# A graph-attention and mixture-of-experts kernel: ScalarE stages the scores, copies the nodes' rows and writes the running maxima back

**Profiler page.** One profiled execution on the slowest core, in us unless ns is written; L12 is line 12 of the kernel. 1 busy time (PEld: TensorE's weight loads), 2 busy tenths in 40 slices (PEclk: granted clock), 3 DMA queues, 4 the chain that ended last, 5 costly groups with the idle time before them and its releaser, 6 DMA issues. The chain is left out here.

```text
span 2263.1 us, 53804 instructions
## 1 busy us (share of the span) xinstructions
PE 1699.5 (75%) x15576; PEld 1518.5 (67%) x15576; DVE 1762.0 (78%) x5235; ACT 922.8 (41%) x1962; POOL 1176.2 (52%) x1182
## 2 busy tenths in 40 slices
PE   0192787787777878777787857378989889987898
PEld 0071666666666667666666646278989889887898
DVE  8772888888888888888888886777677776777775
ACT  0023665656555656565556525222212222222222
POOL 0126777776666666666666000125454555455554
PEclk9995888988898888887888965589999999999999
DMA  6323444444443444444434051524333342334322
GB/s 150 22 104 103 113 112 113 113 114 100 100 103 98 101 100 103 100 101 99 103 95 104 3 180 60 151 89 125 90 116 106 103 128 77 103 103 133 122 86 49
DMA packets 236460, 230.52 MB, mean 102 GB/s; under 512 B 139946, under 2 KB 195393, under 8 KB 236222
## 3 DMA queue, kind: packets, MB, share of 16 engines
q0 software_dynamic: 53760, 148.33, 23.9%
q1 hardware_dynamic: 143582, 79.21, 12.9%
q10 hardware_dynamic: 38912, 0.50, 1.0%
HBM read 194.80 MB, written 35.79 MB: 102 GB/s over the span
## 5 line engine op out<-in xcount | busy, mean ns | idle before, releaser
L753 POOL DMA_INDIRECT big<-table,edge_src x784 | 741.6, 946 | 328.3 <-issue 230.7
L822 PE MATMUL sum_ps<-wrow,onehot 128*128 128x260 f32 x1952 | 592.5, 456 | 227.0 <-DVE wrow L927 226.9
L822 PEld LDWEIGHTS sum_ps<-wrow,onehot 128*128 128x128 f32 x1952 | 421.8, 227 | 310.0 <-issue 178.7
L768 ACT ACTIVATE dist<-iota_row,minus 128x128 bf16<-128x128 f32 x976 | 291.7, 387 | 370.5 <-DVE minus L958 361.6
L1640 ACT ACTIVATE hid<-hid_ps,prm_sb 128x256 f32<-128x256 f32 x448 | 187.9, 470 | 601.5 <-PE hid_ps L1652 571.9
L927 DVE SCALAR_TENSOR_TENSOR wrow<-weight_ps,big 128x1040 f32<-128x1040 f32 x244 | 300.4, 1232 | 32.2 <-issue 27.2
L1650 PE MATMUL hid_ps<-xe_top,w_top 128*128 128x256 f32 x896 | 258.2, 288 | 39.7 <-DVE w_rest L1561 25.8
L1596 POOL DMA_INDIRECT xin<-xr,from_row x112 | 148.4, 1325 | 262.1 <-POOLq L1082 216.5
L1650 PE MATMUL y_ps<-w_top,hid_top 128*128 128x256 f32 x896 | 262.8, 293 | 2.9 <-DVE hid_rest L1561 2.9
L1651 PE MATMUL y_ps<-w_top,hid_rest 128*128 128x256 f32 x896 | 257.4, 287 | 0.0
L1652 PE MATMUL y_ps<-w_rest,hid_top 128*128 128x256 f32 x896 | 257.2, 287 | 0.0
(11 more groups left out here) (256 smaller groups left out, 2847.4 us busy)
## 6 DMA issues: line engine op xcount, KB each, us to landing
big<-in_L_ffn_W SPq DMA_DIRECT2D x32, 1024.0 KB, 8.1
big<-table,edge_src POOLq DMA_INDIRECT x784
b_sb<-in_L_ffn_b SPq DMA_DIRECT2D x56, 128.0 KB
big<-in_x SPq DMA_DIRECT2D x9, 768.0 KB, 12.3
table<-hx SPq DMA_DIRECT2D x24, 264.0 KB, 2.2
xr<-xn SPq DMA_DIRECT2D x6, 903.0 KB
big<-in_x SPq DMA_DIRECT2D x6, 896.0 KB, 10.3
out_x<-big SPq DMA_DIRECT2D x6, 896.0 KB
```

Source lines behind the costliest of these rows:

```text
L753: pool.indirect_dma_start(chunks_in[:, c % PLACES_IN, t, :], None, table, bass.IndirectOffsetOnAxis(ap=src_all[:, c, t:t + 1].bitcast(U32) ...
L768: last = nc.scalar.activation(dist[:, j, t, :], iota_row[:, :], ACT.Abs, bias=minus[:, b, j, t:t + 1])
L822: last = nc.tensor.matmul(sum_ps[:, j % 2, 0:ROW], onehot[:, b, j, t, :], wrow[:, j, t, :, :].rearrange("p h c -> p (h c)"), start=(t == 0 ...
```

**Timings so far.**

- time, median of 3 runs: 2258.98 us (2256.4 to 2259.49)
- profiled execution: 2264.81 us, span 2263.1 us
- busy: PE, DVE, ACT, POOL: 75%, 78%, 41%, 52%
- VectorE, the copies of six periods (700 to 800 us): `dm` x24; `known` x24; `a_s` x20; `cur` (line 987) x6: 4.9 us; 3.7 us and 4.0 us idle before; 3.2 us and 1.8 us idle before; 1.1 us
- ScalarE, the rest of its work in one period (700 to 716 us): lines 773, 781, 790, 809: 2.00, 1.89, 1.94 (after 1.17 us of waiting for TensorE), 0.24 us
- ScalarE, idle before line 768 for VectorE's `minus`, 240 to 1180 us: 290.1 us in 51 waits
- VectorE waiting for the gathers before `a_s`, 150 to 1240 us: 31.3 us in 7 waits, the longest 20.6 us
- TensorE waiting before line 1650 for split weights (line 1561), 1400 to 2263 us: 25.8 us in 13 waits

**Computes.**

```python
# graph attention, 4 heads of 64, on the normalised x
h = (x @ W).reshape(N, HEADS, HEAD_DIM)
e = leaky_relu(a_src[src] + a_dst[dst], 0.2)     # one score per edge and head
m = segment_max(e, dst)
e = exp(e - m[dst])
out = segment_sum((e / segment_sum(e, dst)[dst])[:, :, None] * h[src], dst) + bias
x = x + out
# mixture of 8 experts, the top 2 per row, on the normalised x
h = gelu(einsum('end,edh->enh', xn * ln_g + ln_b, W1) + b1)
y = einsum('enh,ehd->end', h, W2) + b2
x = x + (weights * y_of_the_top_2).sum()
```

**Change tried.** ScalarE takes three jobs of VectorE in each period: the copies of the scores (`stage_scores`), the copies of the nodes' rows and maxima (`recall_nodes`, now at the end of ScalarE's period), and the writing back of the maxima (`keep_maxima`, four copies of which each waits for the one before). `cur` becomes a view of `known`, so that one copy goes away. VectorE makes `minus` at the head of its period and loads its registers later.

The diff also reaches the experts: the parameters have a semaphore of their own and are loaded once the activations of the slot two before are done, not its output; `b2` is awaited where it is added and the transposes no longer wait for either; and `take_y` goes between the splits of W1 and W2.

```diff
...
-            LINKS = 17
+            LINKS = 15
...
-            known = sb("known", [P, HS, D8])
-            cur = sb("cur", [P, HS, D8])
+            known = sb("known", [P, HS, D8 + H])
+            cur = known[:, :, 0:D8]
+            old_max = known[:, :, D8:]
...
             def _(act):
+                win_regs = [act.alloc_register(f"recall_win{j}") for j in range(HS)]
+                pos_regs = [act.alloc_register(f"stage_place{j}") for j in range(HS)]
+
+                def stage_scores(g, b):
+
+                    act.load(pos_regs, ring_i[0:1, bass.ds(HS * g, HS)])
+                    need = act.value_load(await_i[0:1, bass.ds(HS * g + HS - 1, 1)], min_val=1, max_val=CHUNKS)
+                    act.wait_ge(chunks_ready, need)
+                    act.sem_inc(chunks_seen, 1)
+                    mine = [act.snap(reg, min_val=0, max_val=PLACES_IN - 1) for reg in pos_regs]
+                    for j in range(HS):
+                        last = nc.scalar.activation(a_s[:, b, :, j, :],
+                                                    chunks_in[:, bass.ds(mine[j], 1), :, ROW:].rearrange("p o t h -> p (o t) h"),
+                                                    ACT.Copy)
+                    last.then_inc(a_s_staged, 1)
+
+                def recall_nodes(g):
+
+                    act.load(win_regs, win_i[0:1, bass.ds(HS * g, HS)])
+                    mine = [act.snap(reg, min_val=0, max_val=NW) for reg in win_regs]
+                    for j in range(HS):
+                        last = nc.scalar.activation(known[:, j, :].rearrange("p (a h) -> p a h", h=H)[:, 0:3:2, :],
+                                                    dm[:, bass.ds(mine[j], 1), :].rearrange("p o (a h) -> p (o a) h", h=H), ACT.Copy)
+                    last.then_inc(recalled, 1)
+
+                def keep_maxima(g):
+
+                    act.wait_ge(cur_made, g + 1)
+                    mine = [act.snap(reg, min_val=0, max_val=NW) for reg in win_regs]
+                    for j in range(HS):
+                        nc.scalar.activation(dm[:, bass.ds(mine[j], 1), H:].rearrange("p o c -> p (o c)"), highest[:, :, j],
+                                             ACT.Copy).then_inc(kept, 1)
+                        act.wait_ge(kept, HS * g + j + 1)
+
...
                 def period(k, m):
                     marks, maxima, sums = stages(k)
                     if marks:
+                        stage_scores(k + 2, m % 2)
                         mark_edges(k + 2, m % 2)
...
                         nc.scalar.activation(wgt, score[:, :, :, :], ACT.Exp).then_inc(weights_made, 1)
+                        keep_maxima(k + 1)
+                    if marks:
+                        recall_nodes(k + 2)
...
-                def find_maxima(g, mine, link):
+                def find_maxima(g, link):
...
                     dve.wait_ge(win_made, g + 1)
+                    dve.wait_ge(recalled, g + 1)
...
                     nc.vector.tensor_copy(cur[:, :, H:].rearrange(by_head), highest[:, :, :])
-                    keep(0)
                     link(nc.vector.tensor_tensor(old[:, :, 1:], highest[:, :, 0:HS - 1], resets[:, :, 1:], ALU.add))
                     nc.vector.tensor_copy(cur16[:, :, 0, :], cur[:, :, :])
-                    keep(1)
...
                     nc.vector.tensor_tensor(shrink_x[:, :, :], best[:, :, :], highest[:, :, :], ALU.subtract).then_inc(shrink_in, 1)
-                    keep(2)
                     link(nc.vector.tensor_tensor(cur_r[:, :, :], cur[:, :, :], cur16[:, :, 0, :], ALU.subtract))
-                    nc.vector.tensor_copy(cur16[:, :, 1, :], cur_r[:, :, :])
-                    link(keep(3))
+                    link(nc.vector.tensor_copy(cur16[:, :, 1, :], cur_r[:, :, :]))
...
+                    if marks:
+                        offset_windows(k + 2, (m + 2) % TURN)
                     if sums:
                         weight_rows(k, 0, held[0])
-                    if marks:
-                        stage_scores(k + 2, (m + 2) % TURN)
-                    if sums:
                         weight_rows(k, 1, held[1])
...
                     if marks:
+                        load_steps(k + 2, (m + 2) % TURN)
                         take_segments(k + 2, (m + 2) % RING, link)
                     if maxima:
                         find_scores(k + 1, (m + 1) % 2, link)
-                    if marks:
-                        recall_nodes(k + 2, (m + 2) % TURN, link)
...
                     if not new:
+                        sp.wait_ge(gelu_done, FC * q - FC)
+                    sp.dma_start(prm_sb[:, b, :], prm[bass.ds(mine, 1)].rearrange("o p c -> p (o c)")).then_inc(prm_loaded[b], 16)
+                    if not new:
                         sp.wait_ge(y_taken, q - 1)
-                    sp.dma_start(prm_sb[:, b, :], prm[bass.ds(mine, 1)].rearrange("o p c -> p (o c)")).then_inc(prm_loaded[b], 16)
-                    sp.dma_start(b2_sb[:, b, :], b2[bass.ds(mine, 1)].rearrange("o d -> (o d)").partition_broadcast(P)).then_inc(prm_loaded[b], 16)
+                    sp.dma_start(b2_sb[:, b, :], b2[bass.ds(mine, 1)].rearrange("o d -> (o d)").partition_broadcast(P)).then_inc(b2_loaded[b], 16)
...
                 def transpose(q, i, b):
-                    pe.wait_ge(prm_loaded[b], 32 * (i + 1))
                     pe.wait_ge(x_gathered[b], 32 * (i + 1))
...
                     dve.wait_ge(xT_made, q + 1)
+                    dve.wait_ge(prm_loaded[b], 16 * (i + 1))
...
                         cut_rest(nc.vector, w1_rest[:, b, :, :], w1_raw[:, :, :], w1_top[:, b, :, :]).then_inc(w1_split[b], 1)
+                        between()
                         dve.wait_ge(w2_loaded[b], 16 * (i + 1))
...
                     dve.wait_ge(y_made, q + 1)
+                    dve.wait_ge(b2_loaded[b], 16 * (i + 1))
...
```

More of the change, by code:

```diff
@@ L683, in gat_moe @@
             a_s_staged = sem("a_s_staged")
+            chunks_seen = sem("chunks_seen")
+            recalled = sem("recalled")
+            kept = sem("maxima_kept")
             asT_made = sem("asT_made")
@@ L943, in merge, with load_steps, offset_windows @@
                     last.then_inc(merged, 1)
-                def stage_scores(g, m):
+                def load_steps(g, m):
+                    dve.load(pos_regs[m % 3], ring_i[0:1, bass.ds(HS * g, HS)])
+                    dve.load(win_regs[m % 3], win_i[0:1, bass.ds(HS * g, HS)])
+                def offset_windows(g, m):
                     b, r = m % 2, m % 3
[L948 to L954, removed]
                     dve.wait_ge(edges_loaded[r], 16 * 3 * HS * (g // RING + 1) if isinstance(g, int) else loads_of(g, m))
@@ L999, in find_maxima @@
                     link(nc.vector.tensor_tensor(best[:, :, :], cand[:, :, :].rearrange(by_head),
-                                                 known[:, :, H:].rearrange(by_head), ALU.max))
+                                                 old_max.rearrange(by_head), ALU.max))
                     link(nc.vector.tensor_tensor_scan(highest[:, :, :].rearrange("p h j -> p (h j)"),
@@ L1003, in find_maxima @@
                                                       best[:, :, :].rearrange("p h j -> p (h j)"), -BIG, ALU.add, ALU.max))
-                    def keep(j):
-                        return copied(dm[:, bass.ds(mine[j], 1), H:].rearrange("p o c -> p (o c)"), highest[:, :, j])
                     nc.vector.tensor_copy(cur[:, :, H:].rearrange(by_head), highest[:, :, :])
-                    keep(0)
                     link(nc.vector.tensor_tensor(old[:, :, 1:], highest[:, :, 0:HS - 1], resets[:, :, 1:], ALU.add))
                     nc.vector.tensor_copy(cur16[:, :, 0, :], cur[:, :, :])
-                    keep(1)
-                    link(nc.vector.tensor_tensor(best[:, :, :], old[:, :, :], known[:, :, H:].rearrange(by_head), ALU.max))
+                    link(nc.vector.tensor_tensor(best[:, :, :], old[:, :, :], old_max.rearrange(by_head), ALU.max))
                     if later(g, 1):
@@ L1038, in period @@
                     of_sums = windows(m % 3) if sums else None
-                    of_maxima = windows((m + 1) % 3) if maxima else None
+                    if marks:
+                        offset_windows(k + 2, (m + 2) % TURN)
                     if sums:
                         weight_rows(k, 0, held[0])
-                    if marks:
-                        stage_scores(k + 2, (m + 2) % TURN)
-                    if sums:
                         weight_rows(k, 1, held[1])
                     if maxima:
-                        find_maxima(k + 1, of_maxima, link)
+                        find_maxima(k + 1, link)
                     if marks:
@@ L1068, in _ @@
                 before_loop = link.count[0]
-                assert before_loop == 6 + (LOOP0 + 1) * LINKS, before_loop
+                assert before_loop == 4 + (LOOP0 + 1) * LINKS, before_loop
                 with dve.Fori(0, LOOPS) as i:
@@ L1511, in gat_moe @@
```

(15 more changed lines are left out.)

**Forecast.** The prediction took VectorE and the gathers together to bound the attention, and TensorE to pace the experts. Its sum was 2,259 - 90 - 42 = 2,127 us, range 2,080 to 2,190.

**Effect.** The edit saved 5.6% of the run time.

| | before | after |
|---|---|---|
| time, median | 2258.64 us (2256.4 to 2259.49) | 2131.37 us (2128.02 to 2136.91) |
| profiled span | 2263.1 us | 2128.8 us |
| weighted rows, first to last start | 229.1 to 1305.0 us | 227.8 to 1193.3 us |
| from there to the end | 958.1 us | 935.5 us |
| busy: PE, DVE, ACT, POOL | 75%, 78%, 41%, 52% | 78%, 77%, 48%, 54% |

The ratio is 0.944 (95% interval 0.9419 to 0.9462): 127 us less, inside the range and 4 us above the forecast. The traces, one execution each, differ by 134.3 us, of which 111.7 us lie in front of the last weighted rows and 22.6 us behind them; the traced execution of the kernel before took 2264.81 us, some 6 us more than its median. The forecast had 90 and 42.

A forecast was written before the change was run, and what follows sets the result against it.

The forecast's parts named there:

- 90 and 42: Predicted gains in us: 90 in the attention (85 to 95 expected), 42 in the experts from TensorE's waits for `b2`.
- some 190 us taken from VectorE: Attention: moving copies and register loads off VectorE frees about 3 us a period, some 190 us in all.
- about 10 us of a shorter tail: Attention, behind the last gather: about 10 us gained, on top of the gathers' 93 us of waits.
- 15.6 us of work and handovers a period on ScalarE: Attention: ScalarE's distances, other calls, twelve small copies, chain and register loads take 15.6 us a period, just under the gathers' pace.
- a period of 16.1 us: Attention: the period expected after the change, some 16.1 us against 17.6 us before.
- The strongest way to a slower kernel: Attention: ScalarE's handovers and register loads cost 3.5 us more a period, giving about 2,307 us; chance of slower 0.05.
- the next slot's first product comes as much earlier: Experts, TensorE: with the 46.6 us wait for `b2` gone, the next slot's first product starts as much earlier; 42 us counted.

**Why the prediction was right, and where its terms were off.**

The main cause of the gain is that VectorE was given less to do while the gathers had room: the attention's period fell from 17.6 us to 15.8 us, the gathers' pace. GpSimd's waits for VectorE to free a place fell from 93.3 to 5.5 us, and the last weighted rows start 111.7 us earlier. That VectorE held the kernel before shows in what it waited for: between 240 and 1080 us only 1.3 us for other engines, against 78.8 us after the change. These are all its waits of that stretch before that another engine ended:

```profile
DVE a_s L155 <- POOLq L744: 1.1, 3, 0.4
DVE acc L941 <- PE sum_ps L822: 0.2, 1, 0.2
```

The attention's change alone, with the experts as before, took 2148.73 us against 2260.08; the experts' part brought the other 17 us.

**The bound was named rightly.** The prediction held that of some 190 us taken from VectorE only what the gathers wait could come back. With a quarter of the gathers left out, the changed kernel took 2082.18 us in place of 2131.37 and GpSimd waited 172.7 us for VectorE: so it is the gathers that hold the changed kernel. In the timelines of both kernels a gather takes GpSimd 0.95 us and the next starts 0.30 us later; 784 of them make 980 us. The Trainium skill's "DMA: Bandwidth & Descriptors", section "SWDGE vs HWDGE vs iDMA", says that software on GpSimd writes the descriptors of such DMAs. The trace agrees as far as it goes: each gather occupies GpSimd, 946 ns by the median before and after the change, while the DMA engines were busy for only 46% of the time between 240 and 1080 us.

**VectorE held the kernel before by its work, not by the place of `minus`.** The change also makes `minus` earlier, for which ScalarE had waited 312.2 us (240 to 1240 us). Done alone in the kernel before, it gave 3 us (2257.15 against 2260.56); 121.8 us of ScalarE's waiting came back as waits for TensorE's transposed marks.

**The tail was mis-sized.** The step that said "about 10 us of a shorter tail" is the term that failed. From the start of the last gather to that of the last weighted rows it was 62.4 us before and 35.1 us after, 27.3 us less. As long as GpSimd waits for free places, the ring of 16 chunks is full, and what lies in it is still to be worked off when the last gather ends. The runs agree: 62.1 us with only `minus` first and 56.0 us with a quarter of the gathers left out, both with GpSimd waiting; 35.1 us with the maxima back on VectorE, where it waited only 4.9 us. In the three runs that waited, 18 of the 244 weightings were still to start when the last gather began; with the change, and with the maxima back on VectorE, 12. With 84.4 us from the earlier end of the gathers, that makes the 111.7 us.

**ScalarE's bill was about right.** The prediction counted 15.6 us of work and handovers a period on ScalarE, and expected a period of 16.1 us; it came out at 15.8. With a quarter of the gathers left out the period came down to 15.0 us, with ScalarE hardly waiting for chunks. The strongest way to a slower kernel, 3.5 us more a period on ScalarE, did not come: ScalarE still waited 84.8 us for the gathers between 240 and 1080 us.

**Writing the maxima back on ScalarE gains nothing here.** With the maxima written back by VectorE again and the rest as changed, the kernel took 2130.69 us. VectorE had waits to fill: 78.8 us for TensorE's sums and transposed scores between 240 and 1080 us.

**The experts gave about half of what was forecast.** The prediction counted 42 of the 46.6 us of TensorE's waits for `b2`; the step "the next slot's first product comes as much earlier" failed. It holds only where no other engine holds that product to the same moment. Summed over the timeline, 24.4 of the 46.6 us stood at the first two transposes of each change of expert, where the next slot takes new weights. There VectorE sets the start of the next product. TensorE's waits around one such change before, 1551 to 1600 us:

```profile
1553.58 0.66 PE L1659 MATMUL xeT_ps<-ident,xin 128*128 128x128 f32 x4 [0.92 <-DMA b_sb<-in_L_ffn_b]
1562.23 0.58 PE L1650 MATMUL hid_ps<-xe_top,w_top 128*128 128x256 f32 x1 [2.34 <-DVE w_rest L1561]
1571.44 0.66 PE L1659 MATMUL xeT_ps<-ident,xin 128*128 128x128 f32 x4 [2.07 <-DMA b_sb<-in_L_ffn_b]
1579.85 0.38 PE L1650 MATMUL hid_ps<-xe_top,w_top 128*128 128x256 f32 x1 [0.57 <-DVE w_rest L1561]
1588.46 0.66 PE L1659 MATMUL xeT_ps<-ident,xin 128*128 128x128 f32 x4 [2.69 <-DMA b_sb<-in_L_ffn_b]
```

And after, 1436 to 1483 us:

```profile
1448.97 0.57 PE L1674 MATMUL hid_ps<-xe_top,w_top 128*128 128x256 f32 x1 [3.39 <-DVE w_rest L1583]
1466.77 0.38 PE L1674 MATMUL hid_ps<-xe_top,w_top 128*128 128x256 f32 x1 [3.50 <-DVE w_rest L1583]
```

Three waits for `b2` went, of 5.68 us in all, and 3.98 us came back as longer waits for the split weights. VectorE's timeline shows why, here before the product that started at 1562.23 us in the kernel before:

```profile
1554.03 0.69 DVE L1561 TENSOR_TENSOR hid_rest<-hid,hid_top 128x512 fp32r<-128x512 f32 x1
1554.64 0.99 DVE L1707 TENSOR_SCALAR xe<-xeT_ps,prm_sb 128x256 f32<-128x256 f32 x2
...
1558.55 1.23 DVE L1558 CAST w_top<-big 128x2048 fp32r<-128x2048 f32 x1 [1.46 <-issue]
1559.81 2.29 DVE L1561 TENSOR_TENSOR w_rest<-big,w_top 128x2048 fp32r<-128x2048 f32 x1
```

It goes from the hidden rows to the transposed rows without a wait, so transposes that come earlier do not start it earlier. From the start of the last split of hidden rows (1554.03) to the product it was 8.20 us; after the change it was 8.11 us (1440.86 to 1448.97), by these rows of VectorE:

```profile
1440.86 0.69 DVE L1583 TENSOR_TENSOR hid_rest<-hid,hid_top 128x512 fp32r<-128x512 f32 x1
...
1446.54 2.29 DVE L1583 TENSOR_TENSOR w_rest<-big,w_top 128x2048 fp32r<-128x2048 f32 x1
```

Over all changes of expert the waits for split weights rose by 24.5 us, as much as the 24.4 us for `b2` that had stood there; the 22.2 us at the other transposes were gained, near the 22.6 us that the two traces differ behind the attention. A rival was tried: putting a slot's output back behind both splits of the weights left the time at 2131.43 us, so its move between them is not what made those waits grow. In the runs as a whole the experts' part is worth 17 us (2148.73 less 2131.43), since the waits for `b2` differ from run to run, and the trace before is one with long ones. In two other traces with the experts as before (with the attention's change alone, and with only `minus` first) they were 31.9 and 33.7 us, and the waits for split weights 32.1 and 32.3 us, so that these grew by 18 us and not by 24.5. The part of the waits for `b2` at the other transposes was 17.8 and 15.6 us there, and the stretch behind the last weighted rows was 17.4 and 14.3 us longer than after the change: in all three, what stood at the other transposes is about what was gained.

That the total came out 4 us from the forecast is luck: the attention gave about 20 us more than its term (111 us where 90 were counted), and the experts about as much less (17 where 42 were).

**What to carry to other kernels.**

When work is taken from the busiest engine, look for the engine that then runs without a break, and count its number of calls times their spacing: that is the floor of the new period, and the waits in front of it are about the most that can come back, plus the queue that it had built up ahead and that no longer has to be worked off at the end. A wait that is taken away pays only where nothing else would hold the next step to the same moment: follow the next engine's row back from the step, and if it shows no idle time, the wait will stand again under another name. Once another unit sets the pace, moving further small work off the engine that used to need not be worth anything (here it was worth nothing), and undoing that part alone shows it.

**What the runs showed of the hardware that was not expected.**

The small copies cost ScalarE less by themselves than by their order. Four copies of the maxima, each waiting for the one before, took 1.22 us; four of the nodes' rows without such waits took 0.54 us and four of the scores 0.58 us, though each lasts 0.21 us: without waits they overlap. The Trainium skill's "ScalarE: Activation LUTs", section "What ACT_TABLE_LOAD costs", gives 186 ns plus 0.833 ns an element for a call with immediate scale and bias, and about 93 ns of overlap between calls in a row; for 16 elements that is an estimate of 199 ns. The trace agrees nearly: the score copies last 214 ns on average, and four of them in 0.58 us overlap by 0.09 us each.

Between the last copy of the maxima and the first of the next group's rows, ScalarE stood still for 0.65 us, where the registers for the rows' addresses are loaded: more than the four copies behind it took. The loads alone do not cost that. With the maxima written back by VectorE, the same loads stand in front of the same copies, and no idle time is seen before them (timeline of that run, 700 to 716 us):

```profile
707.00 0.22 ACT L841 ACTIVATE weight_ps<-score 128x64 f32<-128x64 f32 x1
707.15 0.49 ACT L790 ACTIVATE known<-dm 128x8 f32 x4
```

So the standstill comes with the chain ahead of the loads. That the wait at the chain's end keeps the loads from being done ahead is a likely reason, which no run tested.
